# Four graph layers on one core: input transposed by DMA blocks and VectorE, first layer norm folded into the attention

**Trace summary.** The page is one execution under the profiler, slowest core; times in us unless marked ns, Lnnn a source line. Parts: engine busy times, 40 slices in busy tenths (PEclk is TensorE's granted clock), DMA queues, the critical chain, the costliest instruction groups (busy, mean ns, idle before and its releaser), DMA issues.

```text
span 1301.9 us, 21283 instructions
## 1 busy us (share of the span) xinstructions
PE 1277.1 (98%) x7912; PEld 1138.8 (87%) x7912; DVE 1004.4 (77%) x2202; ACT 593.6 (46%) x1005; POOL 159.1 (12%) x302
## 2 busy tenths in 40 slices
PE   7899999999999999999999999999999999999996
PEld 6789899898998989889898998989889898998896
DVE  4668788686877868788686886868778687884798
ACT  4444444444444445444444444444444444543442
POOL 1001011010110111111010110101101111110022
PEclk9899999999999999999999999999999999999999
DMA  5010100000010010000100000000000100000000
GB/s 178 1 33 1 33 17 17 32 0 32 16 32 16 0 48 0 32 16 0 48 0 32 16 26 22 0 32 16 32 16 0 48 0 32 16 4 13 1 1 33
DMA packets 29384, 29.17 MB, mean 22 GB/s; under 512 B 2352, under 2 KB 28464, under 8 KB 29360
## 3 DMA queue, kind: packets, MB, share of 16 engines
q1 hardware_dynamic: 27808, 28.32, 6.5%
q0 software_dynamic: 192, 0.52, 0.2%
q10 hardware_dynamic: 1360, 0.01, 0.1%
HBM read 20.45 MB, written 8.39 MB: 22 GB/s over the span
## 4 chain that ended last, share of the span: by engine, by line
PE 95%; DVE 3%; DMA 1%; issue 0%; POOL 0%; ACT 0%; ACTq 0%; DVEq 0%
PE b_ps L395 45%; PE f_ps L395 43%; PE f_ps L490 2%; PE f_ps L436 1%; PE b_ps L507 1%; PE b_ps L490 1%; DMA bias_in<-in_L_gnn_u_b 1%; PE b_ps L537 1%; DVE hf_feat L1200 0%; DVE f_stats L1184 0%; DVE b_stats L1184 0%; DVE f_cand L1141 0%; DVE normed L1200 0%; ACTq L804 0%; DVE f_a_lo L1119 0%
## 5 line engine op out<-in xcount | busy, mean ns | idle before, releaser
L331 POOL TENSOR_TENSOR b_var_eps<-b_moments,eps 128x2 f32<-128x2 f32 x120 | 41.1, 343 | 809.1 <-DVE b_moments L1191 809.1
L801 ACT ACTIVATE b_a_hi<-b_ps 128x512 fp32r<-128x512 f32 x60 | 36.1, 602 | 107.6 <-PE b_ps L395 61.0
L333 POOL TENSOR_TENSOR b_rstd<-b_var_eps,neg_half 128x2 f32<-128x2 f32 x120 | 83.8, 699 | 9.4
L801 ACT ACTIVATE b_a_hi<-normed 128x512 fp32r<-128x512 f32 x60 | 37.8, 630 | 100.0 <-DVE normed L1200 100.0
L801 ACT ACTIVATE f_a_hi<-f_ps 128x512 fp32r<-128x512 f32 x68 | 40.6, 598 | 89.5 <-PE f_ps L395 88.2
L395 PE MATMUL f_ps<-adjT_hi,hf_node_hi 128*128 128x256 f32 x264 | 75.6, 286 | 0.0
L834 ACT ACTIVATE f_gate<-f_ps,bias_r 128x512 f32<-128x512 f32 x66 | 45.5, 689 | 64.4 <-PE f_ps L395 64.2
L395 PE MATMUL f_ps<-adjT_hi,hf_node_lo 128*128 128x256 f32 x264 | 74.5, 282 | 0.0
L395 PE MATMUL f_ps<-adjT_lo,hf_node_hi 128*128 128x256 f32 x264 | 74.5, 282 | 0.0
L801 ACT ACTIVATE b_rh_hi<-b_ps 128x512 fp32r<-128x512 f32 x90 | 53.5, 594 | 41.5 <-PE b_ps L395 41.5
L1228 DVE TENSOR_TENSOR b_rh_lo<-b_ps,b_rh_hi 128x512 fp32r<-128x512 f32 x90 | 61.8, 688 | 8.5 <-ACT b_rh_hi L801 6.3
(11 more groups left out here) (318 smaller groups left out, 4658.9 us busy)
## 6 DMA issues: line engine op xcount, KB each, us to landing
x_front<-in_x SPq DMA_DIRECT2D x16, 512.0 KB, 3.5
x_back<-in_x SPq DMA_DIRECT2D x15, 512.0 KB, 3.4
out<-result SPq DMA_DIRECT2D x15, 512.0 KB, 3.0
x_back<-in_L_gnn_u_w SPq DMA_DIRECT2D x2, 256.0 KB, 9.3
bias_out<-in_L_gnn_bias POOLq DMA_DIRECT2D x4, 128.0 KB, 6.6
b_z<-in_L_gnn_w_w SPq DMA_DIRECT2D x1, 512.0 KB, 11.1
b_gate<-in_L_gnn_w_w SPq DMA_DIRECT2D x1, 512.0 KB, 12.1
b_kept<-in_L_gnn_w_w SPq DMA_DIRECT2D x1, 512.0 KB, 12.9
```

The lines of the kernel that those rows point to most:

```text
L333: pool.tensor_tensor(Y.rstd[:, g], Y.var_eps[:, g], neg_half[:], ALU.pow).then_inc(Y.s_rstd, 1)
L801: return act.activation(dst, src, ACT.Copy)
```

**Starting point.**

| | before |
|---|---|
| median of three runs (lowest to highest) | 1302.68 us (1302.36 to 1303.87) |
| profiled execution's own time / its span | 1303.88 us / 1301.9 us |
| mean granted TensorE clock | 0.996 of full |
| PE busy | 1277.1 us (98%), 7912 matmuls and transposes |
| DVE (VectorE) busy | 1004.4 us (77%) |
| ACT (ScalarE) busy | 593.6 us (46%) |
| POOL (GpSimd) busy | 159.1 us (12%) |
| chain that ended last | PE 95%, DVE 3%, DMA 1% |
| moved by DMA | 29.17 MB, mean 22 GB/s |
| the queue of x and of the result, q1 | 27808 packets, 28.32 MB, 6.5% of 16 engines' span |

**Reference program.**

```python
h = x                                                   # L0: three gated steps
for _ in range(3):
    a = adj @ h;  av = concat([a, a])
    z  = sigmoid(av @ w3.T + b3 + h @ u3.T + bu3)
    r  = sigmoid(av @ w4.T + b4 + h @ u3.T + bu3)
    hv = tanh(av @ w5.T + b5 + (r * h) @ u5.T + bu5)
    h  = (1 - z) * h + z * hv
x = layernorm(x + h)
q, k, v = x @ Wq.T, x @ Wk.T, x @ Wv.T                  # L1: attention without softmax
rel = adj.T * (q @ k.T);  rel = rel / norm(rel, axis=2, keepdims=True)
x = layernorm(x + rel @ v)
x = layernorm(x + (adj @ x) @ weight2 + bias2)          # L2
x = layernorm(x + norm_adj @ (x @ weight3) + bias3)     # L3, norm_adj = D^-1/2 adj D^-1/2
```

**Modification.**

- The input of a pair from the second on is no longer transposed by TensorE. Four DMAs bring it into `x_blocks`, so that the 32 x 32 blocks stand where they belong, in runs of 32 floats (128 bytes), and VectorE transposes each block (`turn_blocks`) straight into `state_f.feat`. Another DMA keeps a copy of it in `input_t`.
- The residual of L0 is added feature-major (`residual`, `new_sum`) before the turn to node-major (`turn_sum`). `x_back` and `summed` go.
- The attention weights are centred over their input rows once, at the start (`centre`). Keys and relation are made from the feature-major sum that is not normalised; the mask then multiplies by 1/var as well, and the squares are taken with the scale std. The transpose of the normalised x (`turn_x1`) and its split go.
- GpSimd makes 1/var and std besides rstd for the first layer norm.
- The order of work on all engines is another one, in `body` and in `finish`.

The core of the diff, cut where only names, semaphores or order change in the same manner:

```diff
+    x_turnable = x.rearrange("b n d -> (b n) d").rearrange("(t r k) (c q i) -> t q k c r i", r=T // 32, k=32, q=4,
+                                                            i=32)
...
-                sp.wait_ge(s_in_turned, upto(p - 1))
+                if not later(p - 1):
+                    sp.wait_ge(s_in_turned, upto(0))
                 sp.wait_ge(state_f.s_node_lo, upto(2 * p - 2))
                 sp.dma_start(x_front[:], x_pairs[p]).then_inc(s_x_front, 16)
-            def load_back(q):
-                sp.wait_ge(main.s_sum, conv(q - 1, 0, 1))
-                sp.dma_start(x_back[:], x_pairs[q]).then_inc(s_x_back, 16)
+            def load_blocks(p):
+                if later(p - 1):
+                    sp.wait_ge(state_f.s_feat, upto(2 * p - 2))
+                for b in range(4):
+                    sp.dma_start(x_blocks[32 * b:32 * b + 32].rearrange("k c (r i) -> k c r i", i=32),
+                                 x_turnable[p, b]).then_inc(s_x_blocks, 16)
+            def keep_input(p):
+                sp.wait_ge(state_f.s_feat, upto(2 * p))
+                if later(p):
+                    sp.wait_ge(main.s_residual, upto(p - 1))
+                sp.dma_start(input_t[:], state_f.feat[:]).then_inc(s_input_t, 16)
+            def keep_last_input():
+                sp.wait_ge(state_f.s_feat, upto(2 * LAST))
+                sp.wait_ge(state_f.s_node_lo, upto(2 * LAST))
+                sp.dma_start(last_pair.input_t, state_f.feat[:]).then_inc(s_input_t, 16)
             def store(Y, q):
                 sp.wait_ge(Y.s_normed, ln(q, 3, 1))
-                sp.dma_start(out_pairs[q + Y.x_before], Y.result[:]).then_inc(s_stored, 16)
+                sp.dma_start(out_pairs[q + Y.pair_before], Y.result[:]).then_inc(s_stored, 16)
             load_front(1)
-            sp.wait_ge(s_prep, 6)
-            sp.dma_start(x_back[:], x_pairs[0]).then_inc(s_x_back, 16)
+            load_blocks(1)
+            keep_input(0)
             with sp.Fori(1, LAST) as p:
                 load_front(p + 1)
-                load_back(p)
+                load_blocks(p + 1)
+                keep_input(p)
                 store(main, p - 1)
+            keep_last_input()
...
+                if j == 0:
+                    pool.wait_ge(Y.s_rstd, ln(q, 0, g))
+                    pool.tensor_tensor(Y.inv_var[:, g], Y.rstd[:, g], Y.rstd[:, g], ALU.mult).then_inc(Y.s_inv_var, 1)
+                    pool.tensor_tensor(Y.std[:, g], Y.var_eps[:, g], Y.rstd[:, g], ALU.mult).then_inc(Y.s_std, 1)
...
+            def base(L, n, k, pair=None):
                 S = L.state
+                if pair is not None:
+                    pe.wait_ge(front.s_z, upto(n - 1, k))
...
-            def turn_h3(Y, q, g):
-                pe.wait_ge(Y.s_h3, upto(q))
-                turn(Y.ps1, g, Y.h3, Y.s_h3_turned)
-            def turn_x1(Y, q, g):
+            def turn_sum(Y, q, g):
+                pe.wait_ge(Y.s_sum_t, upto(q))
+                turn(Y.ps1, g, Y.sum_t, Y.s_sum_turned)
+            def sum_whole(Y, g):
+                return [(Y.sum_hi[:, c, g * N:(g + 1) * N], Y.sum_lo[:, c, g * N:(g + 1) * N]) for c in range(C)]
+            def sum_columns(Y, g, k):
+                at = g * N + k * P
+                return [(Y.sum_hi[:, c, at:at + P], Y.sum_lo[:, c, at:at + P]) for c in range(C)]
+            def keys(Y, q, g):
+                pe.wait_ge(Y.s_sum_lo, upto(q))
+                for k in range(C):
+                    last = product(Y.ps0[:, g, k * N:(k + 1) * N], columns(wqk, k), sum_whole(Y, g))
+                last.then_inc(Y.s_y, 1)
+            def values(Y, q, g):
+                pe.wait_ge(Y.s_sum_lo, upto(q))
                 pe.wait_ge(Y.s_normed, ln(q, 0, g))
-                for k in range(C):
-                    for c in range(C):
-                        last = pe.transpose(Y.ps1[:, g, k * N + c * P:k * N + (c + 1) * P],
-                                            Y.normed[:, g, c, k * P:(k + 1) * P], ident[:])
-                last.then_inc(Y.s_x1_turned, 1)
-            def keys(Y, q, g):
-                pe.wait_ge(Y.s_x1_lo, upto(q, g))
-                for k in range(C):
-                    last = product(Y.ps0[:, g, k * N:(k + 1) * N], columns(wqk, k), graph_whole(Y.x_hi, Y.x_lo, g))
-                last.then_inc(Y.s_y, 1)
-            def values(Y, q, g):
-                pe.wait_ge(Y.s_x1_lo, upto(q, g))
                 for c in range(C):
-                    last = product(Y.ps1[:, g, c * D:(c + 1) * D], graph_columns(Y.x_hi, Y.x_lo, g, c), whole(wvT))
+                    last = product(Y.ps1[:, g, c * D:(c + 1) * D], sum_columns(Y, g, c), whole(wvT))
                 last.then_inc(Y.s_v, 1)
             def relate(Y, q, g):
                 pe.wait_ge(Y.s_y_lo, upto(q, g))
                 for c in range(C):
-                    last = product(Y.ps0[:, g, c * N:(c + 1) * N], graph_columns(Y.x_hi, Y.x_lo, g, c),
+                    last = product(Y.ps0[:, g, c * N:(c + 1) * N], sum_columns(Y, g, c),
                                    graph_whole(Y.y_hi, Y.y_lo, g))
...
             def body(p, q):
                 for k in range(2):
-                    turn_input(p, k)
-                for k in range(2):
                     mix(back, q, k)
                 for k in range(2):
                     base(back, q, k)
-                reset(back, q, 0)
-                mix(front, 2 * p, 0, p)
-                reset(back, q, 1)
+                for k in range(2):
+                    reset(back, q, k)
                 update(back, q, 0)
+                candidate_mixed(back, q, 1)
                 candidate_mixed(back, q, 0)
-                mix(front, 2 * p, 1, p)
-                candidate_mixed(back, q, 1)
-                base(front, 2 * p, 0)
                 candidate_reset(back, q, 0)
                 update(back, q, 1)
+                for k in range(2):
+                    mix(front, 2 * p, k, p)
                 candidate_reset(back, q, 1)
+                for k in range(2):
+                    base(front, 2 * p, k, p)
                 reset(front, 2 * p, 0)
-                base(front, 2 * p, 1)
-                for k in range(2):
-                    turn_h3(main, q, k)
+                turn_sum(main, q, 0)
+                reset(front, 2 * p, 1)
+                turn_sum(main, q, 1)
                 update(front, 2 * p, 0)
-                reset(front, 2 * p, 1)
                 candidate_mixed(front, 2 * p, 0)
+                keys(main, q, 0)
                 update(front, 2 * p, 1)
-                turn_x1(main, q, 0)
+                candidate_reset(front, 2 * p, 0)
+                relate(main, q, 0)
+                keys(main, q, 1)
                 candidate_mixed(front, 2 * p, 1)
-                turn_x1(main, q, 1)
-                keys(main, q, 0)
-                candidate_reset(front, 2 * p, 0)
-                keys(main, q, 1)
-                relate(main, q, 0)
                 candidate_reset(front, 2 * p, 1)
                 values(main, q, 0)
                 relate(main, q, 1)
...
+            def sum_hi(Y, q, k):
+                act.wait_ge(Y.s_sum_t, upto(q, k))
+                copy(Y.sum_hi[:, k], Y.sum_t[:, k]).then_inc(Y.s_sum_hi, 1)
...
-                act.activation(Y.rel_sq[:, g], Y.rel[:, g], ACT.Square).then_inc(Y.s_rel_sq, 1)
+                act.wait_ge(Y.s_std, upto(q, g))
+                for c in range(C):
+                    last = act.activation(Y.rel_sq[:, g, c], Y.rel[:, g, c], ACT.Square, scale=Y.std[:, g, c:c + 1])
+                last.then_inc(Y.s_rel_sq, 1)
...
+            def centre():
+                dve.wait_ge(s_load["v"], 16)
+                dve.wait_ge(s_load["qk"], 32)
+                three = (wq_nat, wk_nat, wv_nat)
+                for i, w in enumerate(three):
+                    dve.tensor_reduce(row_sum[:, i], w, AX.X, ALU.add).then_inc(s_row_sum, 1)
+                dve.wait_ge(s_row_sum, 3)
+                dve.tensor_scalar(row_mean[:], row_sum[:], 1.0 / D, None, ALU.mult).then_inc(s_row_mean, 1)
+                dve.wait_ge(s_row_mean, 1)
+                for i, w in enumerate(three):
+                    for c in range(C):
+                        last = dve.tensor_scalar(w[:, c], w[:, c], row_mean[:, i, c:c + 1], None, ALU.subtract)
+                    last.then_inc(s_centred, 1)
...
+            def first_h(p, k):
+                dve.wait_ge(s_input_t, 16 * p + 16)
+                new_h(front, 2 * p, k, state_f.feat, state_f.s_feat)
+            def residual(Y, L, q, n, k):
+                dve.wait_ge(L.s_kept, upto(n, k))
+                dve.wait_ge(Y.s_input_t, 16 * (q + Y.pair_before) + 16)
+                dve.tensor_tensor(Y.kept[:, k], Y.kept[:, k], Y.input_t[:, k], ALU.subtract).then_inc(Y.s_residual, 1)
+            def new_sum(Y, q, n, k):
+                dve.wait_ge(Y.s_residual, upto(q, k))
+                dve.wait_ge(Y.s_zc, upto(n, k))
```

(234 more changed lines are left out.)

472 lines of the change are left out of this document (222 added, 250 removed).

**Outcome.** Run time went down by 2.3%.

| | before | after |
|---|---|---|
| median of four runs (lowest to highest) | 1303.2 us (1302.36 to 1303.87) | 1272.62 us (1271.80 to 1273.61) |
| ratio, with its 95% interval | | 0.9766 (0.9752 to 0.9779) |
| span of the profiled execution | 1301.9 us | 1270.0 us |

The change takes 30.6 us off, 2.3%. The profiled execution of after took 1271.8 us itself.

A forecast was written before the change was run, and what follows sets the result against it. TensorE was taken to bound the loop. From 1302.7 us, 27.4 us of transposes and 2 us of chain at the end were taken off and 1 us for centring added, giving 1274 us, range 1266 to 1287 us.

The forecast's parts named there:

- TensorE sets the time in the loop, so work taken off it shortens the pass: Loop: TensorE is busy for all of 500 us, so less work shortens the 78.9 us pass unless another engine leads.
- Sixteen transposes at 0.11 us, 1.8 us in a pass: Loop on TensorE: a pass loses 16 transposes of input and normalised x, 0.11 us each, or 1.8 us.
- Nothing else in the loop, 24.8 us in all: Loop: the only gain counted was the removed transposes, 24.8 us over 14 passes.
- The new order, taken as nothing: All queues: their new order is worth between -1 and +5 us, entered as nothing.
- VectorE has 2.2 us more in a pass, and it fits: Loop on VectorE: some 2.2 us more on about 62 us, still under a pass of 77 us.
- Centring costs 1 us at the start: Start: centring three weight matrices takes some 4 us of VectorE, of which 1 us was charged.
- The last pairs gain 2.6 us of transposes and 2 us of shorter chain: End: 24 transposes fewer give 2.6 us; keys no longer waiting for sum, statistics and rstd give 2 us.
- The way to be slower, 4096 pieces of 128 bytes ahead of the copy of the input: Loop DMA queue: pieces take 12.5 us at 49 ns; three times slower gives near 1480 us; chance of slower 0.06.

**Why the prediction was right, and which of its steps were not.**

The forecast was 1274 us in a range of 1266 to 1287; measured were 1272.62 us, from 1303.2 us. The main cause was named: TensorE sets the loop, and a pass has sixteen transposes less on it. They are worth 24.6 of the 30.6 us. But three other terms were wrong. Some 9 us of gain come from the operands' addresses in SBUF, which the forecast did not have; the last pairs gained 0.6 us instead of 4.6; and the start lost 2 us instead of 1. These errors cancel in part, and that the forecast came within 1.4 us is luck to that extent.

- **"TensorE sets the time in the loop, so work taken off it shortens the pass": right.** Over 500 us PE is busy for all 500 before and after, with VectorE at 394 and then 413. With sixteen transposes put back into the changed kernel the pass went from 76.50 to 78.26 us and the time from 1272.6 to 1301.5 us.
- **Sixteen transposes at 0.11 us, 1.8 us in a pass: right.** A group of eight costs 0.88 us and a group of four 0.44 us, 1.76 us together. The record of one transpose lasts 0.27 us, since they overlap; the distance of the starts is what counts. The Trainium skill, TensorE: Matmul & The Clock Gate, Part 4 (PE-mode transpose), gives about 275 ns for one of 128x128 bf16 in a kernel's context. The trace has nearly the same for the record of one in float32 (272 ns), but at that price a pass would have lost an estimated 4.4 us, and the measured 1.76 us decides.
- **Nothing else in the loop, 24.8 us in all: the step that failed.** The pass lost 2.38 us and the loop 33.4 us. The other 0.6 us of a pass are the operands' addresses. Two new tiles of 24 bytes moved everything behind them by 64 bytes in SBUF, and matmuls of 256 columns then follow each other after 117.5 instead of 119.6 ns. With that shift alone the old kernel took 1292.9 us, 9.4 us less; with the shift alone taken back the changed kernel took 1282.5 us, 9.9 us more. Of the gain of 30.6 us a little under a third has nothing to do with what the change computes.
- **The new order, taken as nothing: right in the loop.** At equal addresses and with sixteen transposes more the new order has a pass of 78.26 us, the old one of 78.29 us. In the last pairs it was not tried apart from the rest.
- **VectorE has 2.2 us more in a pass, and it fits: right, and generous.** It is 63.2 us of 76.5 for 62.1 of 78.9, 1.1 us more. The 128 x 512 block transpose takes 0.70 us, a little more than the 0.6 us that were put in.
- **Centring costs 1 us at the start: too low, about 2 us.** On VectorE's timeline after, the centring runs from 26.97 to 30.66 us, 3.7 us in its queue, and the new state comes at 34.06 us; before it came at 32.05 us. VectorE's wait for the tanh, 1.83 us before, hid the rest. Of the 2.0 us, 0.2 had come up ahead of the centring. The start also differs between executions: the first matmul of the lane `back` came at 60.1 to 61.4 us in three kernels with the old order, and at 63.2 to 64.6 us in four with the new one, so the 2.05 us are good to about 1 us. First VectorE before, then after:

```profile
31.25 0.69 DVE L1141 TENSOR_TENSOR f_cand<-f_z,f_cand 128x512 f32<-128x512 f32 x1 [1.83 <-ACT f_cand L846]
32.05 0.69 DVE L1147 TENSOR_TENSOR hf_feat<-f_cand,f_kept 128x512 f32<-128x512 f32 x1
```

```profile
26.97 1.27 DVE L1151 TENSOR_REDUCE row_sum<-hb_feat 128x2 f32<-128x512 f32 x2
...
30.13 0.61 DVE L1157 TENSOR_SCALAR normed<-normed,row_mean 128x256 f32<-128x256 f32 x2
...
34.06 0.69 DVE L1190 TENSOR_TENSOR hf_feat<-f_cand,f_kept 128x512 f32<-128x512 f32 x1
```

- **The last pairs gain 2.6 us of transposes and 2 us of shorter chain: failed, they gain 0.6 us, and that by the addresses.** From the start of the last mix of the lane `back` to the end it takes 135.0 us before and 134.3 us after. With the shift of 64 bytes alone the old kernel takes 134.4 us there, and with the shift alone taken back the changed kernel takes 135.0 us. So at equal addresses the last pairs gain nothing. Busy times of before and then of after, from the end of the last mix of the lane `back` on, cut where the chain last leaves TensorE for a long time (columns: length, PE, PE's loads, DVE, ACT, POOL, clock, DMA share, GB/s):

```profile
1169.50:1224.50 55.00, 55.00 (x288) 46.42 (x286) 32.49 (x52) 24.54 (x40) 0.00 (x0) 1.00 0.03 10
1224.50:1262.30 37.80, 37.35 (x263) 34.40 (x261) 32.47 (x84) 15.91 (x28) 6.75 (x13) 1.00 0.00 1
1262.30:1301.90 39.60, 28.52 (x220) 26.56 (x218) 35.48 (x104) 10.20 (x17) 11.95 (x24) 0.97 0.08 27
```

```profile
1138.20:1194.20 56.00, 56.00 (x292) 47.17 (x291) 35.92 (x58) 26.02 (x44) 0.28 (x1) 1.00 0.05 20
1194.20:1223.10 28.90, 28.90 (x200) 26.65 (x199) 26.59 (x68) 14.06 (x26) 6.57 (x19) 1.00 0.00 1
1223.10:1270.00 46.90, 33.41 (x260) 31.19 (x260) 40.80 (x120) 12.03 (x21) 15.19 (x25) 0.94 0.07 23
```

  TensorE is busy 2.6 us less (118.3 for 120.9 in the three stretches), but it stands idle for 13.5 us and not 11.5. The stretches hold different work (220 matmuls in the last before, 260 after), so that only their sums compare. Transposes do cost TensorE's time here: with 32 put back in these pairs the end took 3.5 us more. So something else in the new end takes back what they give. VectorE is busy for 103.3 us and not 100.4, and GpSimd for 22.0 and not 18.7, and the last stretch, 46.9 us after, has VectorE busy in nearly nine tenths of it. That their added work or the new order there is the cause is a reading of the traces; no run tried it.
- **The way to be slower, 4096 pieces of 128 bytes ahead of the copy of the input: it never came near.** After, the copy is issued at 621.61 us, after the four block loads, lands 2.9 us later, and the new state that overwrites the input starts only at 635.71 us, 11 us of slack. VectorE never waits for it. The small packets are also cheaper than was assumed: the DMA records after hold 61,440 packets of 128 bytes, 813.5 us of engine time together, 13 ns each. The assumed 49 ns are those of the kernel before, whose packets were nearly all of 1,024 bytes. At 13 ns a pair's 4096 pieces take 3.4 us of 16 engines and not 12.5. The next rows are SyncE's timeline and VectorE's:

```profile
615.39 2.96 SPq L316 DMA_DIRECT2D x_blocks<-in_x  x4
621.61 0.54 SPq L324 DMA_DIRECT2D input_t<-hf_feat  x1
```

```profile
614.65 0.70 DVE L1233 STREAM_TRANSPOSE hf_feat<-x_blocks 128x512 f32<-128x512 f32 x1
...
635.71 0.68 DVE L1190 TENSOR_TENSOR hf_feat<-f_cand,f_kept 128x512 f32<-128x512 f32 x1
```

The sum as the runs have it: transposes in the loop -24.6 us (14 x 1.76), addresses in the loop about -8.7 us (14 x 0.62), start +2.05 us, last pairs -0.6 us (addresses as well); -31.9 us in the spans.

**What to carry to other kernels.**

Where one engine is busy in every slice of the loop, price what leaves it by the distance between starts and not by the length of its records, and multiply by the passes; price the first and the last stretch of the program by themselves, as TensorE stands idle in parts of them and a gain of the loop need not come there (here 0 for 2.6 us). A change that allocates a tile moves the addresses of all tiles behind it; where thousands of matmuls run back to back this can be worth a good part of the change (here about 9 of 31 us), so time the old kernel with the same shift, or try a few shifts, before the gain is credited to the idea.

**What the runs showed of the hardware.**

The distance between fp32r matmuls that run back to back at full clock depends on where the operands start in SBUF. `hf_feat` stands for all tiles behind it, which move with it; the weights and `adjT`, ahead of it, never moved (the addresses within a partition are those of the allocator, the distances means of 930 to 1,440 each):

| kernel | start of hf_feat | 256 columns | 512 columns | a pass | time |
|---|---|---|---|---|---|
| before | 68640 | 119.6 ns | 233.9 ns | 78.88 us | 1302.3 us |
| before, 64 bytes further | 68704 | 117.5 ns | 233.2 ns | 78.29 us | 1292.9 us |
| after, addresses of before | 68640 | 119.6 ns | 233.9 ns | 77.14 us | 1282.5 us |
| after | 68704 | 117.5 ns | 233.0 ns | 76.50 us | 1272.6 us |
| after, 32 bytes further | 68736 | 119.8 ns | 228.0 ns | 76.19 us | 1267.8 us |
| after, 128 bytes further | 68832 | 118.3 ns | 233.5 ns | 76.78 us | 1277.1 us |

The two widths don't move together, and equal addresses give equal distances in two quite different orders of work. With 264 matmuls of 256 columns and 180 of 512 in a pass, the distances account for the last two rows as well: -0.3 us and +0.3 us against the changed kernel, as measured.

A matmul reads two operands: the stationary one, loaded into the array, and the moving one, streamed through it. The 512-column matmuls of the loop all have weights, which never moved, as the stationary operand, so there it is the moving operand's start that counts (228.0 or 233 to 234 ns). Among those of 256 columns it is mostly the stationary one. In the old kernel the ones whose moving operand (`adjT`, `norm_adjT` or a weight) never moved went from 119.7 to 117.0 ns with the shift of 64 bytes. Those whose moving operand alone moved stayed at about 118 ns (118.2 and 117.9), and those with both moved at 119.6 ns (119.5 and 119.7). These are my means too, over 100 to 1,040 distances each. Whether it is each start or the relation of the two that counts, the runs don't tell.

Behind a group of fp32 transposes the first fp32r matmul costs 0.08 to 0.10 us more, in groups of eight and of four and in one of two. A transpose of 32 x 32 blocks of 128 x 512 float32 on VectorE takes 0.70 us, about as much as an addition of that size (0.69 us). The Trainium skill, VectorE: DVE Perf Modes, The three transpose paths, says that VectorE transposes only within 32 x 32 blocks; that agrees with the four DMAs here that put the blocks where they belong, 3.4 us from issue to landing for 128 KB in pieces of 128 bytes, at 13 ns of engine time a piece.
